# Attention and expert layer on one core: the first pair of batches is normalised, projected and scored ahead of the other three

## What was changed

The input comes in two transfers (pair 0, the rest), and the projection weights too (queries, then keys and values, these behind the first pair's context columns). VectorE normalises pair 0 alone; its transposes and queries are made, and its scores start. The norm of pairs 1 to 3 stands on VectorE behind pair 0's query scaling, their transposes on TensorE ahead of pair 0's third score bank. Keys for all pairs and the first half of the other pairs' queries follow the scores; the second half and all values follow the tail. The banks are assigned anew: tokens in `ptb`, keys and then values in `ob` and `mb`.

```diff
-            sp.dma_start(x0[:, :, :], x).then_inc(x_in, 16)
-            sp.dma_start(wp[:, 0:3, :, :], wproj[:, 0:3]).then_inc(wp_in, 16)
+            sp.dma_start(x0[:, 0:1, :], x[:, 0:1]).then_inc(x_in[0], 16)
+            sp.dma_start(wp[:, 0, :, :], wproj[:, 0]).then_inc(wq_in, 16)
+            sp.dma_start(x0[:, 1:PAIRS, :], x[:, 1:PAIRS]).then_inc(x_in[1], 16)
...
                 for b in (0, 1):
                     load_columns(b, part)
+            sp.dma_start(wp[:, 1:3, :, :], wproj[:, 1:3]).then_inc(wkv_in, 16)
...
-            dve.wait_ge(x_in, 16)
-            layernorm(x0, 0, PAIRS, xn_ready)
-            for h in range(2):
-                c = slice(h * D, (h + 1) * D)
-                dve.wait_ge(xnT_ps, 2 * h + 2)
-                dve.tensor_copy(xnT[:, 1, c], xnT_banks[h][1][:, c]).then_inc(xnT_dve, 1)
+            dve.wait_ge(x_in[0], 16)
+            layernorm(x0, 0, 1, xn_ready)
+            tokens_to_sbuf(0)
+            dve.wait_ge(x_in[1], 16)
             q_to_sbuf(0)
-            q_to_sbuf(1)
-            dve.wait_ge(consts_ready, CONSTS)
-            dve.tensor_copy(sel[:, :, :], self32).then_inc(sel_ready, 1)
+            layernorm(x0, 1, PAIRS, xn_ready)
...
                         dve.tensor_reduce(mx[:, 4 * n + j:4 * n + j + 1], score_bank(j), AXX, ALU.max)
+                        if n == 0 and j == 0:
+                            tokens_to_sbuf(1)
+                        if n == 0 and j == 1:
+                            dve.wait_ge(consts_ready, CONSTS)
+                            dve.tensor_copy(sel[:, :, :], self32).then_inc(sel_ready, 1)
...
                     if n == 0:
+                        q_to_sbuf(1)
                         dve.wait_ge(v_ps, 2)
                         dve.tensor_copy(vn[:, 2:4, :], v_banks[1][:, :]).then_inc(v_dve, 1)
...
-            for h in range(2):
-                pe.wait_ge(xn_ready, 2 * h + 2)
-                for k in range(KD):
-                    for n in (2 * h, 2 * h + 1):
-                        transpose(xnT_banks[h][k][:, n * P:(n + 1) * P], xn[:, n, k * P:(k + 1) * P], xnT_ps if n % 2 else None)
-            pe.wait_ge(wp_in, 16)
-            project_queries(0)
-            project_queries(1)
-
-            project_keys(0)
+            tokens_transposed(0)
+            pe.wait_ge(wq_in, 16)
+            pe.wait_ge(xnT_act, 1)
+            pe.wait_ge(xnT_dve, 1)
+            for m in range(KD):
+                project_queries(0, m)
...
+                        if n == 0 and j == SB - 1:
+                            tokens_transposed(1)
                         for k in range(KD):
...
                 if n == 0:
+                    pe.wait_ge(wkv_in, 16)
+                    pe.wait_ge(xnT_act, 2)
+                    pe.wait_ge(xnT_dve, 2)
+                    project_keys(0)
                     project_keys(1)
-                    project_values(0)
+                    project_queries(1, 0)
                     pe.wait_ge(k_act, 1)
                     pe.wait_ge(k_dve, 1)
...
                     ins.then_inc(tail_ps, 1)
                     if n == 0:
+                        project_queries(1, 1)
+                        project_values(0)
                         project_values(1)
...
                         if n == 0 and j < 2:
-                            pe.wait_ge(v_dve if j else v_act, 1)
+                            pe.wait_ge(q_dve if j else q_act, 2)
```

More of the change, by code:

```diff
@@ L85, in build @@
         x2T_cols = tail[:, P:3 * P].rearrange("p (k t) -> p k t", k=KD)
-        xnT_banks = [ptb, [scores[:, 2 * BANK:3 * BANK], tail]]
+        head_cols = [slice(0, P), slice(P, PAIRS * P)]
         q_banks = [[ob, mb], ptb]
         k_banks = [ob, mb]
-        v_banks = ptb
+        v_banks = [ob, mb]
         logit_cols = tail[:, 3 * P:3 * P + E]
@@ L146, in build @@
         rw8 = sb("rw8", [P, E])
-        x_in, wp_in, wo_in, rw_in = sem("x_in"), sem("wp_in"), sem("wo_in"), sem("rw_in")
+        x_in = [sem("x_in_first"), sem("x_in_rest")]
+        wq_in, wkv_in, wo_in, rw_in = sem("wq_in"), sem("wkv_in"), sem("wo_in"), sem("rw_in")
         ring_in = [[sem(f"ring_in{i}_{part}") for part in range(2)] for i in range(TSLOTS)]
@@ L330, in split_hi, with tokens_to_sbuf, q_to_sbuf @@
                 act.copy(whi[u // IC % 2][:, chunk_cols(u)], packed(u)).then_inc(whi_done, 1)
-            def q_to_sbuf(h):
-                act.wait_ge(q_ps, 2 * h + 1)
-                c = slice(h * D, (h + 1) * D)
-                act.activation(qT[:, 0, c], q_banks[h][0][:, c], ACT.Copy, scale=SCALE).then_inc(q_act, 1)
-            for h in range(2):
-                c = slice(h * D, (h + 1) * D)
-                act.wait_ge(xnT_ps, 2 * h + 1)
-                act.copy(xnT[:, 0, c], xnT_banks[h][0][:, c]).then_inc(xnT_act, 1)
+            def tokens_to_sbuf(g):
+                c = head_cols[g]
+                act.wait_ge(xnT_ps, 2 * g + 1)
+                act.copy(xnT[:, 0, c], ptb[0][:, c]).then_inc(xnT_act, 1)
+            def q_to_sbuf(g):
+                c = head_cols[g]
+                act.wait_ge(q_ps, 2 * g + 1)
+                act.activation(qT[:, 0, c], q_banks[g][0][:, c], ACT.Copy, scale=SCALE).then_inc(q_act, 1)
+            tokens_to_sbuf(0)
             q_to_sbuf(0)
-            q_to_sbuf(1)
+            tokens_to_sbuf(1)
             act.wait_ge(k_ps, 1)
             act.copy(kT[:, 0, :], k_banks[0][:, :]).then_inc(k_act, 1)
-            act.wait_ge(v_ps, 1)
-            act.copy(vn[:, 0:2, :], v_banks[0][:, :]).then_inc(v_act, 1)
+            q_to_sbuf(1)
             for m in range(PAIRS + 3):
@@ L365, in _ @@
                                    accum_out=rs[:, 4 * n + 3:4 * n + 4]).then_inc(exp_done, 1)
+                    if n == 0:
+                        act.wait_ge(v_ps, 1)
+                        act.copy(vn[:, 0:2, :], v_banks[0][:, :]).then_inc(v_act, 1)
                 if m == PAIRS:
@@ L495, in layernorm, with tokens_to_sbuf, q_to_sbuf @@
                                       ALU.subtract, ALU.mult).then_inc(ready, 1)
[L497 to L500, removed]
-            dve.wait_ge(x_in, 16)
-            layernorm(x0, 0, PAIRS, xn_ready)
-            for h in range(2):
-                c = slice(h * D, (h + 1) * D)
-                dve.wait_ge(xnT_ps, 2 * h + 2)
-                dve.tensor_copy(xnT[:, 1, c], xnT_banks[h][1][:, c]).then_inc(xnT_dve, 1)
+            def tokens_to_sbuf(g):
+                c = head_cols[g]
+                dve.wait_ge(xnT_ps, 2 * g + 2)
+                dve.tensor_copy(xnT[:, 1, c], ptb[1][:, c]).then_inc(xnT_dve, 1)
+            def q_to_sbuf(g):
+                c = head_cols[g]
+                dve.wait_ge(q_ps, 2 * g + 2)
+                dve.tensor_scalar(qT[:, 1, c], q_banks[g][1][:, c], SCALE, None, ALU.mult).then_inc(q_dve, 1)
+            dve.wait_ge(x_in[0], 16)
+            layernorm(x0, 0, 1, xn_ready)
+            tokens_to_sbuf(0)
+            dve.wait_ge(x_in[1], 16)
             q_to_sbuf(0)
-            q_to_sbuf(1)
-            dve.wait_ge(consts_ready, CONSTS)
-            dve.tensor_copy(sel[:, :, :], self32).then_inc(sel_ready, 1)
+            layernorm(x0, 1, PAIRS, xn_ready)
             def router_max(r):
@@ L657, in _, with project_queries @@
                 mm(tail[:, 0:P], ident[:, :], ident[:, :], start=True, stop=True)
[L659 to L664, removed]
-                    for k in range(KD):
-                        ins = mm(q_banks[h][m][:, c], wp[:, 0, k, m * P:(m + 1) * P], xnT[:, k, c], start=k == 0,
-                                 stop=k == KD - 1)
-                    ins.then_inc(q_ps, 1)
+            def tokens_transposed(g):
+                pe.wait_ge(xn_ready, 1 if g == 0 else PAIRS)
+                pairs = (0,) if g == 0 else range(1, PAIRS)
+                for k in range(KD):
+                    for n in pairs:
+                        transpose(ptb[k][:, n * P:(n + 1) * P], xn[:, n, k * P:(k + 1) * P],
+                                  xnT_ps if n == pairs[-1] else None)
+            def project_queries(g, m):
+                c = head_cols[g]
+                for k in range(KD):
+                    ins = mm(q_banks[g][m][:, c], wp[:, 0, k, m * P:(m + 1) * P], xnT[:, k, c], start=k == 0,
+                             stop=k == KD - 1)
+                ins.then_inc(q_ps, 1)
             def project_keys(m):
-                pe.wait_ge(*((q_act, 1), (q_dve, 1))[m])
                 for k in range(KD):
@@ L677, in project_values @@
             def project_values(i):
-                pe.wait_ge(*((q_act, 2), (q_dve, 2))[i])
+                pe.wait_ge(*((k_act, 1), (k_dve, 1))[i])
                 for n in (2 * i, 2 * i + 1):
@@ L800, in _ @@
                     if n == 0:
+                        project_queries(1, 1)
+                        project_values(0)
                         project_values(1)
                 if 0 <= o < PAIRS:
+                    if o == 0:
+                        pe.wait_ge(v_act, 1)
                     if o >= 1:
```

## The computation

```python
def _layernorm(x, eps=1e-05):
    m = jnp.mean(x, axis=-1, keepdims=True); v = jnp.var(x, axis=-1, keepdims=True)
    return (x - m) / jnp.sqrt(v + eps)

def attention(x, ctx, wq, wk, wv, wo):            # x: 8 x 56 x 256, ctx: 8 x 1500 x 256
    q, k_new, v_new = x @ wq.T, x @ wk.T, x @ wv.T
    k = jnp.concatenate([ctx, k_new], axis=1)     # 1556 keys
    v = jnp.concatenate([ctx, v_new], axis=1)
    attn = jax.nn.softmax(q @ k.transpose(0, 2, 1) / 16, axis=-1)
    return (attn @ v) @ wo.T

def experts(x, router_w, gate_w, up_w, down_w):   # 8 experts, hidden 512
    w = top_p_weights(softmax(x @ router_w.T), 0.9)
    return sum((silu(x @ gate_w[e].T) * (x @ up_w[e].T)) @ down_w[e].T * w[:, e:e+1] for e in range(8))

x = x + attention(_layernorm(x), ctx, wq, wk, wv, wo)
x = x + experts(_layernorm(x), router_w, gate_w, up_w, down_w)
```

## Where the time went without the edit

| what | before |
|---|---|
| time, median of 3 (lowest to highest) | 226.43 us (225.84 to 226.88) |
| span of the profiled execution | 225.9 us |
| TensorE products busy (PE) | 210.5 us, 93% |
| TensorE weight loads busy (PEld, overlap PE) | 168.6 us, 75% |
| VectorE (DVE) busy | 140.8 us, 62% |
| ScalarE (ACT) busy | 86.3 us, 38% |
| chain that ended last, by engine | PE 85%, DVE 11%, DMA 2%, issue 1% |

### One profiled run, no edit

One profiled execution on the slowest core, in us unless ns is written; L12 is line 12 of the kernel. 1 busy time (PEld: TensorE's weight loads), 2 busy tenths in 40 slices (PEclk: granted clock), 3 DMA queues, 4 the chain that ended last, 5 costly groups with the idle time before them and its releaser, 6 DMA issues.

```text
span 225.9 us, 3202 instructions
## 1 busy us (share of the span) xinstructions
PE 210.5 (93%) x1142; PEld 168.6 (75%) x1142; DVE 140.8 (62%) x305; ACT 86.3 (38%) x176; POOL 19.3 (9%) x22
## 2 busy tenths in 40 slices
PE   7999999999999947199999999999999999999992
PEld 7853836557367636198989899898998998989991
DVE  2723332355376789964767777677776776776543
ACT  2120514224153344043346454545454645354221
POOL 7100000000000437721000000000000000000000
PEclk9999999999999997557999999999999999999998
DMA  6998999999999953407100160520700000000002
GB/s 227 417 415 292 317 414 354 391 395 419 410 407 415 414 244 80 198 0 241 41 0 0 32 250 0 196 83 3 278 1 0 3 1 0 0 0 3 0 0 81
DMA packets 9158, 39.69 MB, mean 176 GB/s; under 512 B 1144, under 2 KB 1592, under 8 KB 9144
## 3 DMA queue, kind: packets, MB, share of 16 engines
q1 hardware_dynamic: 8892, 39.27, 45.5%
q10 hardware_dynamic: 252, 0.23, 0.3%
HBM read 39.03 MB, written 0.46 MB: 175 GB/s over the span
## 4 chain that ended last, share of the span: by engine, by line
PE 85%; DVE 11%; DMA 2%; issue 1%; ACT 0%; DVEq 0%
PE scores L718 25%; PE ptb L731 17%; PE scores L778 9%; PE ob L718 9%; PE ob L757 8%; DVE nr L483 2%; PE ptb L649 2%; PE ptb L718 2%; DMA x<-xp 2%; PE ptb L681 2%; PE tail L739 1%; PE scores L649 1%; PE mb L746 1%; DVE stats L468 1%; DVE nr L489 1%; PE tail L797 1%
## 5 line engine op out<-in xcount | busy, mean ns | idle before, releaser
L408 ACT CAST hhi<-rows 128x448 fp32r<-128x448 f32 (+1 forms) x33 | 18.2, 556 | 51.1 <-DVE rows L604 47.5
L718 PE MATMUL scores<-x2hi,whi 128*128 128x448 f32 (+1 forms) x98 | 37.6, 383 | 0.0
L718 PE MATMUL scores<-x2hi,wlo 128*128 128x448 f32 (+1 forms) x98 | 36.1, 368 | 0.0
L718 PE MATMUL scores<-x2lo,whi 128*128 128x448 f32 (+1 forms) x98 | 35.9, 366 | 0.0
L610 DVE TENSOR_TENSOR hlo<-rows,hhi 128x448 fp32r<-128x448 f32 (+1 forms) x33 | 20.1, 611 | 20.5 <-ACT hhi L408 20.5
L330 ACT CAST whi<-ring 128x768 fp32r<-128x768 f32 x32 | 26.2, 832 | 1.1 <-DMA ring<-wffn 1.1
L616 DVE TENSOR_TENSOR wlo<-ring,whi 128x768 fp32r<-128x768 f32 x24 | 23.0, 959 | 2.7
L731 PE MATMUL ptb<-hhi,whi 128*128 128x448 f32 (+1 forms) x66 | 24.0, 364 | 0.0
L731 PE MATMUL ptb<-hhi,wlo 128*128 128x448 f32 (+1 forms) x66 | 23.6, 358 | 0.0
L731 PE MATMUL ptb<-hlo,whi 128*128 128x448 f32 (+1 forms) x66 | 23.5, 356 | 0.0
L604 DVE TENSOR_TENSOR rows<-rows 128x448 f32<-128x448 f32 (+1 forms) x33 | 20.0, 610 | 3.4 <-ACT rows L414 2.4
(11 more groups left out here) (140 smaller groups left out, 299.4 us busy)
## 6 DMA issues: line engine op xcount, KB each, us to landing
rows<-ctx_n SPq DMA_DIRECT2D x24, 512.0 KB, 11.3
ring<-wffn SPq DMA_DIRECT2D x16, 768.0 KB, 6.1
ring<-ctx_t SPq DMA_DIRECT2D x8, 1000.0 KB, 8.9
ring<-ctx_t SPq DMA_DIRECT2D x8, 500.0 KB, 6.7
wp<-wproj SPq DMA_DIRECT2D x1, 768.0 KB, 5.3
x<-xp SPq DMA_DIRECT2D x1, 512.0 KB, 3.6
wp<-wproj SPq DMA_DIRECT2D x1, 256.0 KB, 7.8
out<-rows SPq DMA_DIRECT2D x2, 112.0 KB
```

What stands on the lines that cost most here:

```text
L408: act.copy(hhi[u % 2][:, t], hid[u % 2][:, t]).then_inc(hhi_done, 1)
L718: ins = mm(dst[:, tokens], w[k], xx[:, k, tokens], start=n == 0, stop=n == 3 * KD - 1)
```

## Forecast, written ahead of the run

It took TensorE to bound the kernel until pair 1's scores: 0.1 us won at the start, 0.8 us waited for the norm, pair 1 at about 29.6 us, 1.0 us late, nothing absorbed later; 227.4 us, range 226.5 to 228.3.

## Measured

The edit cost 1.2% of the run time.

| what | before | changed |
|---|---|---|
| time, median of 4 (lowest to highest) | 226.59 us (225.84 to 226.88) | 229.06 us (227.80 to 230.85) |
| ratio to before, 95% interval | | 1.0125 (1.0086 to 1.0163) |
| span of the profiled execution | 225.9 us | 228.8 us |
| PE / DVE / ACT busy | 210.5 / 140.8 / 86.3 us | 211.0 / 142.7 / 86.3 us |
| chain that ended last: PE / DVE / DMA | 85% / 11% / 2% | 83% / 8% / 5% |

What follows compares the result with a forecast made beforehand.

Steps and rivals of the forecast that it cites:

- TensorE waits 0.8 us for the other pairs' norm: Ahead of pair 0's third score bank: banks end at 14.6 us, tokens ready at 15.4, so TensorE waits 0.8 us.
- Inputs keep their slack: Closing step on the input transfers in the new order: they keep their slack; no waiting time was given for them.
- the two first banks end at 14.6 us: Pair 0's scores on TensorE: start at 11.2 us instead of 15.46, and two score banks end at 14.6 us.
- three pairs' norm: VectorE behind pair 0's query scaling: starts at 11.0 us, needs about 4.3 us, tokens ready at 15.4 us.
- the start-up products hold TensorE: Kernel start: unchanged start-up products hold TensorE to 8.74 us; old transposes began at 8.86, so only 0.1 us is won.
- The work behind the third bank: TensorE from the third bank's end near 18 us, through keys, queries, tail, values and probability transposes, to pair 1 at about 29.6.
- the old wait for the values' copy: Transposes of pair 0's probabilities: run without this wait, taking 1.5 us instead of 2.1.
- TensorE absorb anything: After pair 1's start: TensorE absorbs nothing later of the 1.0 us by which pair 1 begins late.
- near 6.5 us: Kernel start, VectorE: the first pair's norm should be done near 6.5 us, estimated from four pairs' 4.36 to 9.45.

## Review

### Why the prediction was wrong

The prediction said 227.4 us, 226.5 to 228.3, and the changed kernel took 229.06 us, against 226.59 before. It forecast a loss, but of 0.4%, and gave half of its chance to no change beyond half a per cent; the loss was 1.25%. Its sum in short: pair 1's scores begin 1.0 us later than before, mainly because TensorE waits 0.8 us for the other pairs' norm ahead of pair 0's third score bank, and no transfer is waited for.

**Main cause.** The context columns for the second and third score bank of pair 0 are the last big part of the first transfers, and the new order makes everything but one bank wait for them. In two profiled executions of the changed kernel TensorE stood 2.72 and 1.41 us until they had landed, began the second bank at 15.19 and 14.81 us, and came to pair 1 at 32.76 and 30.80 instead of 28.56 us. Behind that start lie 16.0 us of TensorE work without a gap: two banks, the other pairs' transposes, all keys, three quarters of the queries, all values, the transposed probabilities (17.6 us where the second bank ran at the lower clock). Had the second bank followed the first at once, at 12.4 and 13.3 us, pair 1 would by the same sum have begun at 28.4 and 29.3 us. In the old order the first half of the keys and all queries ran ahead of the scores, while the columns were still on their way; its second bank began near 17.2 us with all columns in, and 11.4 us lay behind it. To come out even with the old 28.56 us, the new order needed the bank to start at 28.56 - 16.0 = 12.6 us. No kernel here had the columns that early: 14.0 us with whole transfers, 14.3 with the parts in arrays of their own, 14.55 with the weights alone whole, 14.7 and 15.05 as changed.

**"Inputs keep their slack" is the step that failed.** By this step no transfer would be waited for in the new order, so the wait for the columns stood in the sum at nothing. The sum let the two first banks end at 14.6 us, so the second one would have had to start near 12.9 us; that its columns would be there was assumed and not worked out from the transfers. They landed at 15.05 and 14.7 us, and TensorE waited 2.72 and 1.41 us. The wait that the sum did forecast, 0.8 us for the other pairs' norm ahead of the third bank, did not come: three pairs' norm took 4.4 us as forecast (4.3), their tokens were ready by 15.7 us at the latest, and the bank in front ended later, at 16.7 and 18.7 us.

**The split made the landing later, which the sum left out.** With input and weights in whole transfers and the new order kept, the kernel took 227.51 us (ratio 1.006), and with the split parts each in an array of its own 227.45 us (ratio 1.004). So about 1.5 to 2 us of the loss go with small transfers cut out of larger arrays, and about 1 us with the order. (The split was only taken back within the new order; the old order with split transfers was not run.) The changed kernel's eight executions also lie far apart, from 227.80 to 230.85 us, and the five with arrays of their own close together, from 227.36 to 227.74. The forecast of 227.4 us agrees with what the new order takes without the split, but by luck: the prediction had its 1.0 us from a wait for the norm, and in the run with whole transfers there was none; TensorE waited 0.61 us for the columns instead, and its start-up products ended at 9.33 and not 8.74 us.

**Right:** the start-up products hold TensorE, so the early input wins nothing by itself (the first transposes began at 8.08 us in one execution of the changed kernel and, behind a later end of those products, at 9.00 in the other, against 8.86 before). The work behind the third bank came as summed, 11.5 us to pair 1 against 11.6: the tail and the maxima were ready before values and queries were done, and the old wait for the values' copy was gone. Nor did TensorE absorb anything while the pairs lasted: from pair 1's first scores to the third pair's residual sum it was 46.4 us in every trace, before and after.

**Not foreseen: the clock behind the wait.** In the first profiled execution the granted clock was 0.5 in the second bank, the lower of the two levels (1.2 GHz), after TensorE had stood 2.72 us, and the bank took 3.48 instead of 1.90 us. One line of the windows view inside that bank:

```profile
16.00:17.00 1.00, 1.00 (x6) 0.38 (x4) 0.00 (x0) 0.00 (x0) 0.00 (x0) 0.50 1.03 420
```

In the second execution, after 1.41 us, it stayed at 1.00. With only the weights whole TensorE stood 2.41 us and the clock fell too (bank 3.53 us); behind 0.61 us with both transfers whole, 1.02 with the input alone whole and 1.04 with arrays of their own it stayed. With 13 products of the identity added to fill the gap the bank ran at the full clock, but the median was 228.86 us, against 229.06; so the fall costs 1.6 us at that place in some executions and is not the main loss. Since those products also delayed the bank, by 0.2 to 0.6 us, what the fall costs in the median stays open.

**Not settled.** Behind the pairs, late starts of pair 1 do not pass to the end one for one. In the second execution of the changed kernel pair 1 was only 0.4 us later than with arrays of their own (30.80, 30.39), but the spans were 226.9 and 225.3 us. The other 1.2 us came in the first 11 us of the experts: the granted clock between 95 and 105 us was 0.50 in the one (of before, too: 0.51) and 0.81 in the other. From the windows view, first the changed kernel, then arrays of their own:

```profile
95.00:105.00 10.00, 8.95 (x42) 8.95 (x43) 7.44 (x29) 4.07 (x8) 2.38 (x2) 0.50 0.07 12
```

```profile
95.00:105.00 10.00, 7.64 (x54) 7.40 (x55) 7.59 (x30) 4.49 (x9) 2.00 (x2) 0.81 0.14 32
```

In TensorE's low-clock stretch it is busy 8.95 of 10 us for fewer instructions. Over all eight traces the stretch from the experts' first products to the first down projection took 14.7 to 16.05 us, the longer the lower the granted clock between 95 and 105 us (about 16.0 at 0.50 and 0.51, 15.6 at 0.60, 14.7 at 0.81). It did not follow the head: the earliest pair 1 (28.56 us, the kernel before) has the longest stretch, and the latest (32.76) one of 15.63. So nothing here shows that a late head makes it likelier; whether each execution draws it anew, eight traces do not tell. In the other direction, the stretch from the third pair's residual sum to the experts' products was 19.8 us in the changed kernel (79.19 to 99.00) and 20.75 us in the one trace of before (74.99 to 95.74): two VectorE steps beside GpSimd's work there took 1.74 and 1.85 us before, 1.05 and 1.67 after. All seven traces of the new order have 19.5 to 19.8 us here. But the one trace of before is a long one: its span of 225.9 us is above those of all 21 later executions of that kernel (223.8 to 225.8), so the 20.75 may be chance, and how much of it is lasting is open.

### What to carry to other kernels

Bringing a stage forward moves its consumers up to its inputs: before counting the gain, add up the bytes ahead of every operand and put its landing beside the new time of use, for the old trace shows no wait where there was slack. Work that was ahead of a late input is not idle filling that may go anywhere; here it covered the transfer, and moved behind it, it became the length of the chain. And a small transfer cut out of a larger array can take as long as the whole (here 5.5 us for a third of the weights, 5.3 for all of them), so check how its rows lie in memory before splitting it.

### What the runs showed of the hardware

- How the rows of a transfer lie bears on its rate. 256 KB of query weights, 2 KB out of every 8 KB, took 5.5 us; the same rows as one dense array took 2.7 us; 768 KB, 6 KB out of every 8 KB, took 5.3 us. So neither the length of the rows alone (2 KB in both of the first) nor their spacing alone (8 KB in the first and the last) sets it. The DMA engines counted as busy most of the time (share 0.88 at 109 GB/s). The Trainium skill (DMA: Bandwidth & Descriptors, Latency and other measured facts) tells of the rate of copies between tensors in device memory falling to half at large power-of-two row pitches, and advises to pad the pitch or to lay tiles out contiguously; its pitches begin at 512 KiB. The dense array here agrees with that advice, but not shown is that the pitch is the cause, since 6 KB of every 8 KB moved at the full rate (412 GB/s from 2.9 to 5.4 us in the kernel before). Why the small parts are slow, the runs don't show.
- Single-column VectorE steps of pair 0's norm took 1.00 us where their like took 0.16, while GpSimd built constants (2.31 us for two selects from 3.94 us on), so that norm ended at 7.1 and not near 6.5 us. Timeline of the changed kernel:

```profile
4.03 1.00 DVE L488 SCALAR_TENSOR_TENSOR nr<-nr 128x1 f32<-128x1 f32 x1
5.07 0.16 DVE L494 SCALAR_TENSOR_TENSOR nr<-nr 128x1 f32<-128x1 f32 x1
5.26 1.00 DVE L488 SCALAR_TENSOR_TENSOR nr<-nr 128x1 f32<-128x1 f32 x1
```

  The Trainium skill (SBUF — State Buffer, Who interferes with whom) states that a VectorE instruction with two inputs in SBUF contends with a GpSimd instruction that reads SBUF, and that the ports they share are locked exclusively. These lengths agree with it, and the second long step ends at 6.26 us, as the selects do at 6.25; no run here took GpSimd's work away. It cost nothing, since the start-up products held TensorE longer.
- The same start-up products ended between 8.0 and 9.3 us in different executions, which moved the first bank by up to 1.3 us (10.37 to 11.67); the wait for the columns behind it was the shorter for a later bank. Why they end at different times, the runs don't show.
